# Residuals and a value bias written into PSUM ahead of the products, eps in the statistics, new orders

**Trace summary.** The page is one execution under the profiler, slowest core; times in us unless marked ns, Lnnn a source line. Parts: engine busy times, 40 slices in busy tenths (PEclk is TensorE's granted clock), DMA queues, the critical chain, the costliest instruction groups (busy, mean ns, idle before and its releaser), DMA issues.

```text
span 89.1 us, 2118 instructions; the slowest of 8 cores (88.0 to 89.1 us)
## 1 busy us (share of the span) xinstructions
PE 77.3 (87%) x901; PEld 57.2 (64%) x901; DVE 53.5 (60%) x132; ACT 39.7 (45%) x64; POOL 21.3 (24%) x37
## 2 busy tenths in 40 slices
PE   4999978995999999999999979699976999999700
PEld 1365636664775889695867767376463898999500
DVE  1003679996036987408699998789999721073170
ACT  6002021308996312496957211974792375243100
POOL 6900000193000261700000540700005620036030
PEclk9999999999999999999999999999999999999999
DMA  0989999999997000000000000000000000001001
GB/s 8 320 142 194 135 257 297 343 377 319 386 313 276 7 0 4 7 0 0 0 7 0 0 0 7 0 4 0 7 0 0 0 0 0 7 0 54 5 0 59
DMA packets 2457, 7.88 MB, mean 88 GB/s; under 512 B 272, under 2 KB 528, under 8 KB 2064
## 3 DMA queue, kind: packets, MB, share of 16 engines
q1 hardware_dynamic: 2448, 7.75, 30.0%
HBM read 7.48 MB, written 0.26 MB: 87 GB/s over the span
## 4 chain that ended last, share of the span: by engine, by line
PE 53%; DVE 19%; DMA 7%; ACT 7%; issue 6%; POOL 2%; SPq 1%; POOLq 1%; DVEq 0%
PE ps L246 52%; DMA qk<-in_qk 7%; DVE rneg L740 7%; ACT probs L576 6%; DVE probs L758 4%; DVE acc L761 2%; PE ps L249 2%; DVE context L769 1%; SPq L237 1%; POOL resid_ff L1110 1%; DVE stats L786 1%; POOLq L160 1%; POOL rstd L1102 1%; POOL xg L1106 1%; DVE ca_q L735 1%
## 5 line engine op out<-in xcount | busy, mean ns | idle before, releaser
L576 ACT ACTIVATE probs<-ps 128x1024 f32<-128x1024 f32 x24 | 23.6, 1023 | 11.9 <-PE ps L246 11.8
L1102 POOL TENSOR_TENSOR rstd<-vare,neg_half 128x1 f32<-128x1 f32 x8 | 4.8, 601 | 46.9 <-DVE vare L792 46.9
L758 DVE TENSOR_SCALAR probs<-probs 128x1024 f32<-128x1024 f32 x16 | 10.8, 689 | 3.9 <-ACT probs L576 3.9
L740 DVE TENSOR_REDUCE rneg<-ps 128x4 f32<-128x1024 f32 x8 | 9.4, 1219 | 0.9 <-PE ps L246 0.8
L246 PEld LDWEIGHTS ps<-ca_normT,w 128*128 128x128 f32 x64 | 8.3, 191 | 0.8 <-issue 0.3
L605 ACT ACTIVATE hidden<-ps,wo_pack 128x128 f32<-128x128 f32 x16 | 5.5, 366 | 7.1 <-PE ps L246 7.0
L246 PE MATMUL ps<-ca_normT,w 128*128 128x128 f32 x64 | 8.7, 276 | 0.0
L246 PE MATMUL ps<-w,hidden 128*128 128x256 f32 x32 | 8.4, 380 | 0.0
L761 DVE STREAM_TRANSPOSE acc<-ps 128x256 f32<-128x256 f32 x12 | 5.3, 442 | 4.9 <-PE ps L246 4.8
L1106 POOL TENSOR_TENSOR xg<-xn,rows 128x256 f32<-128x256 f32 x6 | 5.1, 853 | 2.9 <-DVE xn L795 2.9
L246 PEld LDWEIGHTS ps<-w,hidden 128*128 128x128 f32 x32 | 5.4, 191 | 0.4
(11 more groups left out here) (93 smaller groups left out, 134.8 us busy)
## 6 DMA issues: line engine op xcount, KB each, us to landing
w<-in_L_xattn_w SPq DMA_DIRECT2D x2, 1024.0 KB, 16.5
rows<-in_rows SPq DMA_DIRECT2D x1, 1152.0 KB, 14.0
sa_in<-in_sa_in SPq DMA_DIRECT2D x1, 768.0 KB, 12.9
ca_kv<-in_ca_kv SPq DMA_DIRECT2D x1, 512.0 KB, 12.4
xq_pack<-in_xq SPq DMA_DIRECT2D x1, 386.0 KB, 3.5
ck<-in_ck SPq DMA_DIRECT2D x1, 384.0 KB, 5.8
wo_pack<-in_wo_l SPq DMA_DIRECT2D x1, 266.5 KB, 10.3
qk<-in_qk SPq DMA_DIRECT2D x1, 256.0 KB, 6.6
```

The source lines that it names most:

```text
L576: nc.scalar.activation(probs[2 * t + kt][:, 2 * p:2 * p + 2, :], ps[:, at:at + 2, :], ACT.Exp, scale=SCALE).then_inc(*ph.exp_done.next(t, ...
L740: nc.vector.tensor_reduce(rneg[:, t, half, 2 * p:2 * p + 2, :], ps[:, at:at + 2, :].rearrange("p j (e n) -> p j e n", e=EO), AX.X, ALU.max ...
L758: nc.vector.tensor_scalar(at, at, CLIP_LO, CLIP_HI, ALU.max, ALU.min).then_inc(*ph.clip_done.next(t, kt, p))
L1102: nc.gpsimd.tensor_tensor(rstd[:, t:t + 1], vare[:, t:t + 1], neg_half[:, t:t + 1], ALU.pow).then_inc(*rstd_done.next(t))
```

**Old kernel.**

| what | value |
|---|---|
| time, median of 3 runs | 90.95 us (90.8 to 100.56) |
| profiled execution, its own time | 90.89 us |
| its span, slowest core | 89.1 us (cores 88.0 to 89.1) |
| PE / DVE / ACT / POOL busy | 77.3 / 53.5 / 39.7 / 21.3 us |
| chain that ended last | PE 53%, DVE 19%, DMA 7%, ACT 7%, issue 6%, POOL 2% |
| granted TensorE clock, 40 slices | 9 of 9 in each |

**Computes.**

```
l0:  V,K = ctx@Wv+bv, ctx@Wk+bk; Q = x@Wq+bq
     out = softmax(Q K^T / 4) V @ Wo + bo + x
     x = gamma * (out - mean) * rsqrt(var + 1e-6) + beta
sa:  a = mha(x, x, x, mask); x = LN(x + a, g1, be1)     exp(clip(scores)), eps 1e-5
     the mask is over queries: a masked query's attention is 0
ca:  a = mha(x, ctx, ctx);   x = LN(x + a, g2, be2)
ff:  x = LN(x + gelu(x@w1 + b1) @ w2 + b2, g3, be3)
```

**Patch.** Before the products, ScalarE copies the residual rows into the output bank of PSUM (`seed_out`, `seed_down`), and the products add to it (start is False on all of them). l0's value bias is put into the bank of the value product in the same way (`seed_v`), in place of GpSimd's addition. VectorE's `residual` and `last_residual` are gone; statistics and normalisation read PSUM. The query mask of sa, once a factor in `residual`, is now multiplied into the reciprocal denominators (`keep_queries`, four small instructions). `add_eps` is gone: the aggregate gets a third group of statistics with count 0, mean 0 and a sum of squares of D * eps beside the two of `bn_stats`. The start writes zeros to every bank of PSUM once, where all nine fills went to bank 0. Banks and the orders of all engines are new.

```diff
+            def seed_v(t):
+                nc.scalar.copy(ps[:, l0.bank["v"][t], 0:D], first_rows[:, 0, :]).then_inc(*l0.v_seeded.next(t))
+            def seed_out(ph, t):
+                nc.scalar.copy(ps[:, ph.bank["out"][t], 0:D], resid[phases.index(ph)][:, t, :]).then_inc(*ph.out_seeded.next(t))
+            def seed_down(t):
+                nc.scalar.copy(ps[:, BANKS["ff"]["down"][t], 0:D], resid[3][:, t, :]).then_inc(*down_seeded.next(t))
...
-                last = mm(ps[:, ph.bank["out"][t], 0:D], ctxT[:, p, t, :], w[ph.name]["o"][:, p, :], first, not first)
+                last = mm(ps[:, ph.bank["out"][t], 0:D], ctxT[:, p, t, :], w[ph.name]["o"][:, p, :], False, not first, shared=True)
...
-                last = mm(ps[:, BANKS["ff"]["down"][t], 0:D], hidden[:, f, tile(t)], w2[:, f, :], f == 0, f == FT - 1)
+                last = mm(ps[:, BANKS["ff"]["down"][t], 0:D], hidden[:, f, tile(t)], w2[:, f, :], False, f == FT - 1,
+                          shared=True)
...
-            fill(START_FILL, 0)
+            for bank in range(8):
+                fill(1, bank)
+            fill(START_FILL - 8, 0)
...
+            def keep_queries(t, p):
+                nc.vector.tensor_scalar(rden[:, t, p], rden[:, t, p], keep[:, t:t + 1], None, ALU.mult
+                                        ).then_inc(*sa.den_kept.next(t, p))
...
-            def moments(t, stats_done):
-                nc.vector.bn_stats(stats[:, t, :], y[:, t, :]).then_inc(*stats_done.next(t))
-            def mean_var(t, mv_done):
-                nc.vector.bn_aggr(mv[:, t, :], stats[:, t, :]).then_inc(*mv_done.next(t))
-            def add_eps(t, eps, var_done):
-                nc.vector.tensor_scalar(vare[:, t:t + 1], mv[:, t, 1:2], eps, None, ALU.add).then_inc(*var_done.next(t))
+            def moments(t, later, bank, stats_done):
+                nc.vector.bn_stats(stats[:, later, t, 0:6], ps[:, bank, 0:D]).then_inc(*stats_done.next(t))
+            def mean_var(t, later, mv_done):
+                nc.vector.bn_aggr(mv[:, t, :], stats[:, later, t, :]).then_inc(*mv_done.next(t))
             def norm_rows(ph, t):
-                nc.vector.tensor_scalar(xn[:, t, :], y[:, t, :], mv[:, t, 0:1], rstd[:, t:t + 1],
+                nc.vector.tensor_scalar(xn[:, t, :], ps[:, ph.bank["out"][t], 0:D], mv[:, t, 0:1], rstd[:, t:t + 1],
                                         ALU.subtract, ALU.mult).then_inc(*ph.xn_done.next(t))
...
+            nc.vector.memset(stats[:, :, :, 6:8], 0.0)
+            nc.vector.memset(stats[:, 0, :, 8:9], D * l0.eps)
+            nc.vector.memset(stats[:, 1, :, 8:9], D * ca.eps).then_inc(eps_ready, 1)
```

One place of the new orders, at the end of ca on GpSimd, is typical:

```diff
-            pool.wait_ge(*ca.var_done.at(1))
+            pool.wait_ge(*ca.mv_done.at(1))
             root(1, ca.rstd_done)
-            pool.wait_ge(*ff_var.at(0))
-            root(0, ff_rstd)
+            pool.wait_ge(*ca.xn_done.at(1))
             scale_rows(ca, 1)
             pool.wait_ge(*ca.xg_done.at(1))
             shift_rows(ca, 1)
-            pool.wait_ge(*ff_var.at(1))
+            pool.wait_ge(*ff_mv.at(0))
+            root(0, ff_rstd)
+            pool.wait_ge(*ff_mv.at(1))
             root(1, ff_rstd)
```

More of the change, by code:

```diff
@@ L44 @@
 BANKS = {
[L45 to L55, removed]
+    "l0": {"q": (0, 7), "k": (6, 7), "v": (6, 7), "turn": (6, 3),
+           "max": {(0, 0): (0, 4), (0, 1): (0, 2), (1, 0): (0, 2), (1, 1): (4, 2)},
+           "scores": {(0, 0): (0, 6), (0, 1): (6, 4), (1, 0): (2, 4), (1, 1): (2, 6)}, "acc": ((0, 1), (1, 0)),
+           "out": (4, 5), "xnT": ((3, 2), (1, 7))},
+    "sa": {"q": (0, 1), "k": (4, 0), "v": (6, 0),
+           "scores": {(0, 0): (4, 2), (0, 1): (4, 6), (1, 0): (2, 6), (1, 1): (4, 2)}, "acc": ((1, 0), (2, 1)),
+           "out": (0, 5), "xnT": ((0, 4), (4, 5))},
+    "ca": {"q": (4, 0), "k": (4, 2), "v": (1, 0),
+           "scores": {(0, 0): (0, 2), (0, 1): (2, 6), (1, 0): (0, 6), (1, 1): (2, 6)}, "acc": ((4, 1), (5, 0)),
+           "out": (4, 1), "xnT": ((2, 3), (2, 3))},
+    "ff": {"up": {(t, f): bank for t, banks in enumerate(((4, 6, 0, 7, 7, 3, 4, 0), (4, 0, 2, 3, 7, 3, 0, 0)))
                    for f, bank in enumerate(banks)},
-           "down": (1, 2)},
+           "down": (5, 1)},
 }
@@ L169, in build @@
         ident, mask = sb("ident", [P, P]), sb("mask", [P, EO])
-        x_rows, y, xn, xg = (sb(n, [P, T, D]) for n in ("x_rows", "y", "xn", "xg"))
+        x_rows, xn, xg = (sb(n, [P, T, D]) for n in ("x_rows", "xn", "xg"))
         resid = [sb(f"resid_{n}", [P, T, D]) for n in ("l0", "sa", "ca", "ff")]
@@ L225, in build @@
         zeros_ready, ident_filled, ident_ready = sem("zeros_ready"), sem("ident_filled"), sem("ident_ready")
-        mask_ready, max_ready, ones_ready, half_ready = (sem(n + "_ready") for n in ("mask", "max", "ones", "half"))
+        mask_ready, max_ready, ones_ready, half_ready, eps_ready = (sem(n + "_ready") for n in ("mask", "max", "ones", "half", "eps"))
         keep_ready, resid0_ready, beta_b2_ready = sem("keep_ready"), sem("resid0_ready"), sem("beta_b2_ready")
         up_full, gelu_done, down_full = (Signal(sem(n), ORDERS["ff"][n]) for n in ("up_full", "gelu_done", "down_full"))
-        ff_y, ff_stats, ff_mv, ff_var = (Signal(sem(n), ORDERS["ff"][n]) for n in ("ff_y", "ff_stats", "ff_mv", "ff_var"))
+        down_seeded, ff_stats, ff_mv = (Signal(sem(n), ORDERS["ff"][n]) for n in ("down_seeded", "ff_stats", "ff_mv"))
         ff_rstd, ff_scaled, ff_out = (Signal(sem(n), ORDERS["ff"][n]) for n in ("ff_rstd", "ff_scaled", "ff_out"))
@@ L269, in project_tile @@
                 for half in range(HALVES):
-                    last = project(ph.bank[z][t], w[ph.name][z], before.normT, tile(t), half, slice(half * P, (half + 1) * P))
+                    for k in range(KT):
+                        last = mm(ps[:, ph.bank[z][t], half * P:(half + 1) * P], w[ph.name][z][:, k, half * P:(half + 1) * P],
+                                  before.normT[:, k, tile(t)], half == 0 and k == 0, half == 1 and k == KT - 1, shared=True)
                 last.then_inc(*full.next(t))
@@ L275, in project_v @@
                 for k in range(KT):
-                    last = mm(ps[:, ph.bank["v"][t], 0:D], srcT[:, k, tile(t)], w[ph.name]["v"][:, k, :], k == 0, k == KT - 1)
+                    last = mm(ps[:, ph.bank["v"][t], 0:D], srcT[:, k, tile(t)], w[ph.name]["v"][:, k, :],
+                              k == 0 and not ph.bias, k == KT - 1, shared=ph.bias)
                 last.then_inc(*ph.v_full.next(t))
@@ L282, in max_scores @@
                         at, bank = slice(32 * j, 32 * j + 32), l0.bank["max"][t, half][j // 2] + j % 2
-                        last = mm(ps[:, bank, e * S:(e + 1) * S], l0.q[at, half, e, tile(t)], l0.kT[at, half, :])
+                        last = mm(ps[:, bank, e * S:(e + 1) * S], l0.q[at, half, e, tile(t)], l0.kT[at, half, :],
+                                  e == 0, e == 1, shared=True)
                         if e and j % 2:
@@ L373, in _ @@
+            turn_neg(1)
+            pe.wait_ge(*l0.exp_done.at(0, 1, 0))
             scores(l0, 0, 0)
             subtract_max(0, 0)
[L375 to L381, removed]
-            pe.wait_ge(*l0.negT_out.at(1))
-            subtract_max(1, 1)
@@ L395, in _ @@
[L395 to L402, removed]
-            attend(l0, 1, 1, 1, first=True)
-            pe.wait_ge(*l0.exp_done.at(1, 0, 1))
-            attend(l0, 1, 0, 1)
-            pe.wait_ge(loaded["ca_kv"], 16)
@@ L407, in _ @@
-            project_half(ca, "k", 1)
-            project_half(ca, "k", 0)
+            pe.wait_ge(*l0.exp_done.at(0, 0, 0))
+            attend(l0, 0, 1, 0, first=True)
+            attend(l0, 0, 1, 1, first=True)
+            attend(l0, 0, 0, 0)
+            pe.wait_ge(*l0.exp_done.at(0, 0, 1))
+            attend(l0, 0, 0, 1)
+            pe.wait_ge(*l0.exp_done.at(1, 0, 0))
+            scores(l0, 1, 1)
+            subtract_max(1, 1)
+            pe.wait_ge(loaded["wo_l0"], 16)
+            pe.wait_ge(*l0.out_seeded.at(0))
@@ new lines, in _ @@
+            pe.wait_ge(*l0.ctxT_out.at(0, 0))
+            project_out(l0, 0, 0, first=True)
+            pe.wait_ge(*l0.ctxT_out.at(0, 1))
+            project_out(l0, 0, 1)
+            attend(l0, 1, 0, 1, first=True)
+            pe.wait_ge(*l0.exp_done.at(1, 1, 1))
+            attend(l0, 1, 1, 1)
+            attend(l0, 1, 0, 0, first=True)
+            pe.wait_ge(*l0.exp_done.at(1, 1, 0))
+            attend(l0, 1, 1, 0)
+            pe.wait_ge(*l0.acc_turned.at(1, 1))
+            project_v(ca, 1)
@@ L409, in _ @@
             pe.wait_ge(*l0.xn_done.at(0))
             turn_norm(l0, 0)
+            pe.wait_ge(*l0.ctxT_out.at(1, 1))
+            project_out(l0, 1, 1, first=True)
             pe.wait_ge(*l0.ctxT_out.at(1, 0))
-            project_out(l0, 1, 0, first=True)
-            pe.wait_ge(*l0.ctxT_out.at(1, 1))
-            project_out(l0, 1, 1)
+            project_out(l0, 1, 0)
             pe.wait_ge(loaded["sa_in"], 16)
```

(232 more changed lines are left out.)

397 lines of the change are left out of this document (184 added, 213 removed).

**Predicted.** The prediction took the kernel as bound by TensorE for most of its length. From 90.95 us it took 0.64 us at the tail and 1.5 us of TensorE's regained idle time, giving 88.8 us, within 87.3 to 90.7.

**After the run.** The kernel now needs 2.4% less time.

The kernel after takes 88.69 us (88.62 to 88.69, 4 runs) against 90.94 us: a ratio of 0.9759, 95% interval 0.972 to 0.9798, or 2.25 us less. Now and then an execution of a kernel here takes some 10 us longer, with a lower granted clock on one die; the ratios and their intervals leave such executions out, the medians and ranges do not.

What follows compares the result with a forecast made beforehand.

Steps and rivals of the forecast that it cites:

- the tail: After tile 1's last down product: residual addition and eps leave VectorE's serial steps, minus 0.64 us for certain.
- the second term: 42 to 69 us: VectorE sheds 2.4 us; half of TensorE's 3.2 us idle time regained, minus 1.5 us.
- New orders alone can't gain in those stretches: 23 to 55 and 69 to 82 us: TensorE idles little or not at all, and no product is taken away.
- The strongest way to slower: ScalarE's seeds hold output products and exponentials, with new bank clashes: about 93 us; slower by over 2% 0.07.
- six late seeds: Part of the way to 93 us: six seeds in ScalarE's order between exponentials, late by 0.45 us each.

**Why the prediction was right, and where it was not.**

It forecast 88.8 us and named two terms, 0.64 us at the tail and 1.5 us in the middle; 88.69 us were measured. The sum held, the second term did not. That the sum held is in part luck: what the second term promised in the middle and did not bring was made up elsewhere, by a shorter wait at 20 us and a tail 0.17 us shorter than forecast.

**Main cause.** Of the 2.25 us, 0.8 are the tail: with the change made at the last norm of the kernel before alone, the ratio was 0.9908 (0.84 us). The other 1.4 us lie ahead of the tail, 0.9 of them in waits of TensorE's, and they come from the shed VectorE work together with the new orders and banks, from neither alone. The new orders with residuals and eps back on VectorE took 93.3 us, the new work in the old orders 92.4 us (90.9 with one residual back on VectorE, which frees a bank), the old work in the old orders 90.9, both new 88.7.

**The tail, forecast at 0.64 us: right in kind, a little small.** The residual addition (0.46 us) and eps (0.18 us) went. The unnamed rest is GpSimd's power at 0.55 instead of 0.72 us. In the old form VectorE's scaling reads two SBUF tensors while the root runs, in the new form one of them is in PSUM. The Trainium skill, "GPSIMD Engine Reference", section 1, says that GpSimd shares its SBUF interfaces with VectorE, with contention when VectorE has two SBUF inputs. The two roots of the kernel with the tail alone changed, 0.72 and 0.55 us, agree. So do the new orders with eps back on VectorE (0.55 us) and with residuals and eps back (0.72 us). Two SBUF inputs are not enough for it, though: with the residuals alone back the root took 0.55 us beside such a scaling. There it began 0.04 us behind the scaling, where the roots of 0.72 us begin 0.16 us or more behind it.

**The middle, forecast as half of 3.2 us of TensorE's idle time between 42 and 69 us regained: this is the step that failed.** On core 3 the waits of 50 to 57 us grew from 1.38 to 1.69 us, and those of 60 to 70 us shrank from 1.32 to 0.50: 0.5 us net for 1.5. The forecast counted 2.4 us of instructions taken off VectorE there, four additions of each kind; only three of each stand between 42 and 69 us, 1.8 us (ca's tile 1 has its own at 70.0 and 71.2 us). And it did not count what the change adds. The mask is four multiplications of 0.22 us, normalising from PSUM takes 0.54 us where it took 0.41 from SBUF, and three clips beside GpSimd's row operations take 0.89 to 1.04 us for 0.68. Nor does its sum hold what the bank costs that now stays full until the rows are normalised: with the new work in the old orders ca's second scores waited 0.89 us for such a bank, and TensorE 0.80 us more for their exponentials. The new orders turn the rows first, while the exponentials of the first scores run, and let the second scores follow.

**"New orders alone can't gain in those stretches" (23 to 55 and 69 to 82 us): it left the rest out.** At 20 us TensorE waited 0.98 us for maxima. The new order puts ca's key products there, 0.37 us are left, and 0.61 us of waiting go with no work of VectorE's shed; that shorter wait (0.38 us) is in the kernel with residuals and eps put back too. Likewise ca's last output product now stands among the up products, in place of a 0.83 us wait.

Sum over core 3's waits of 0.1 us and more behind the first loads: 4.6 us before, 3.7 after. With the tail this is 1.7 of the 2.25 us. From the first score products (11.13 us before, 11.43 after) to the end of the down products core 3 takes 72.04 and 70.84 us, 1.2 us less; the 0.3 us beyond the named waits lies in smaller pieces that no run places. The last 0.2 us are between this core and the time of the slowest.

**The strongest way to slower, about 93 us by seeds and bank clashes: it did not come, but it was a real one.** The new work in the old orders took 92.4 us by just such a clash, though not by six late seeds: with that bank freed at VectorE's addition it took 90.9 us.

**What stayed open.** Which of the new orders matter was not tried one by one, and the banks changed with them. The new orders with the old work also kept the mask in the denominators, 0.9 us of VectorE's, so its 93.3 us overstate what the orders alone cost. And 1.4 us of it is the clock. An estimate with both taken off is 91.0 us, still no gain over the kernel before. How much of TensorE's time the longer clips cost was not tried.

**What to carry to other kernels.**

Work taken off an engine between two waits of TensorE is worth what the order behind it can use. Price the tail by its rows, and the middle only after asking which bank, buffer or engine the new form holds longer. When a result moves from SBUF to staying in PSUM, the bank's hold is lengthened by the whole norm (here 1.9 us from the first read to the last, where the addition that used to free it took 0.5), and whatever wants all eight banks waits for it. A tuned order and the work it was tuned for are one thing: exchanging either alone cost 2 to 3% here, and with one bank freed it gave nothing.

**What the runs showed of the hardware.**

- A wait of TensorE of 1.6 to 1.8 us was followed by a lower clock in some cores and not in others of one execution: with 1.78 us, six cores of eight (mean granted clock 0.967 to 0.971), with 1.60 us two of eight, with 0.89 and 1.06 us none at that place. The kernel with two waits of 0.89 and 0.80 us had no such core in its traced execution and one or two (0.973 or 0.974) in two others, without a trace to say where. One dip costs its core 1.4 to 1.5 us, nearly as much as the wait. By the Trainium skill, "TensorE: Matmul & The Clock Gate", Part 1, an idle TensorE goes back from 2.4 to 1.2 GHz, and the chip's look at the engine's activity runs free of the kernel, which fits cores that differ under the same wait.
- Normalising (one input, 128x256 in float32) takes 0.54 us from PSUM and 0.41 from SBUF; statistics take 0.43 from either. The Trainium skill, "VectorE: DVE Perf Modes", section "Why PSUM operands drop a tier", says that a PSUM operand in float32 falls to the single rate for lack of a second read port; the 0.13 us agree.
- VectorE's clip of 128x1024 takes 0.68 us, and 0.89 to 1.04 us for the three that run beside GpSimd's row operations in the kernel after.
- ScalarE's copy of 128x256 into PSUM takes 0.38 us, as out of PSUM (0.37).
- In the kernel with the new work in the old orders two seeds lay in banks whose last group had not covered all their columns, and half of the columns' sums lacked the seed. The Trainium skill, "PSUM — Partial Sum Buffer", "The four PSUM rules", says that writes of ScalarE and VectorE leave untouched the bits by which a product adds or overwrites, and that a first matmul clears them over the whole bank. The change also writes zeros to all banks at the start and starts a group once per bank in the products of query and key tiles; no run here took the times of this apart.
